# An eight-core cross-attention kernel: VectorE forms the low parts of the keys, a table names a PSUM bank for each use, and the steps stand in another order

## What was changed

- `low_k` moves from GpSimd to VectorE. Its ten instructions are the same subtraction.
- The four PSUM tensors become one, `banks`, of eight. Each use on TensorE has a bank in a table (`MAX_BANK` has two neighbouring ones). `holders` finds for each use which one had the bank before, and `banks_free` waits for the reader of that one.
- All tables of step numbers are new. `END` is 1947. Each queue's order changes with them, those of SyncE and GpSimd too. Some landmarks of TensorE's table (element, step: before, after): second chunk of `first_keys` 122, 164; `project_q` of element 0 219, 122; last step of `project_q` of element 1 350, 271; first step for the maxima 460, 503; first `scores` 718, 697; `denominators` of elements 0, 3, 5, 7: 790, 1224, 1520, 1782 before and 769, 1206, 1477, 1717 after; last `project_out` 2009, 1927.
- The keys of the fourth element get a semaphore of their own, `k_fourth`, since their DMAs no longer all stand behind those of the third. The first `reciprocals` no longer waits for all values to be copied and for all `rest_of_k`.

The number of matmuls, vector, scalar and GpSimd instructions and DMAs, and their sizes, stay as they were. Every engine's instructions are the same but for the ten that move.

```diff
-LD_X = ((35,), (102,), (296,), (337,), (535,), (684,), (751,), (1001,))
+LD_X = ((14,), (41,), (103,), (233,), (428,), (571,), (649,), (776,))
-LD_WK = ((7, 12, 16, 21),)
-LD_WK_IP = ((26,),)
-LD_WQ = ((53,),)
-LD_OBJ = ((172,),)
+LD_WK = ((0, 10, 5, 14),)
+LD_WK_IP = ((23,),)
+LD_WQ = ((19,),)
+LD_OBJ = ((62,),)
-LD_WO = ((412,),)
+LD_WO = ((78,),)
-HI_WK = ((58, 62, 89, 94),)
-HI_TXT = ((50, 67, 85, 143),)
-HI_WQ = ((196,),)
-HI_WIP = ((131,),)
+HI_WK = ((42, 58, 78, 153),)
+HI_TXT = ((39, 66, 141, 145),)
+HI_WQ = ((98,),)
+HI_WIP = ((126,),)
-LO_WK = ((90, 95, 99, 103),)
-LO_TXT = ((55, 73, 107, 149),)
-LO_WIP = ((152,),)
+LO_WK = ((47, 64, 154, 170),)
+LO_TXT = ((68, 158, 162, 166),)
+LO_WIP = ((140,),)
-FIRST_AT = ((96, 122, 148, 161),)
+FIRST_AT = ((73, 164, 176, 189),)
-Q_AT = ((219, 229, 255), (327, 340, 350), (413, 422, 451), (554, 564, 578), (627, 656, 670), (819, 833, 882), (938, 952, 1145), (1208, 1248, 1325))
+Q_AT = (
+    (122, 131, 141), (202, 227, 271), (333, 344, 378), (439, 467, 494), (555, 594, 620), (686, 714, 744), (805, 910, 928), (1090, 1105, 1186),
+)
-END = 2030
+END = 1947
...
-        a_ps = ps("a_ps", [P, 2, 512], F32)
-        b_ps = ps("b_ps", [P, 2, 512], F32)
-        r_ps = ps("r_ps", [P, 2, 512], F32)
-        t_ps = ps("t_ps", [P, 2, 512], F32)
+        banks = ctx.enter_context(nc.psum_tensor("banks", [P, 8, 512], F32))
...
+def holders(order, banks):
+    latest, before = {}, {}
+    for use in order:
+        name, b, x = use
+        mine = banks[name][b][x]
+        before[use] = []
+        for bank in mine:
+            if bank in latest and (latest[bank], bank) not in before[use]:
+                before[use].append((latest[bank], bank))
+            latest[bank] = use
+    return before
...
             def scores_for_max(b, a):
-                if a > 0 or b > 0:
-                    pe.wait_ge(max_done, 5 * b + a)
+                banks_free("maxima", b, a)
             def scores(b, u):
-                if n >= 2:
-                    pe.wait_ge(exp_done, n - 1)
+                banks_free("scores", b, u)
...
-            def low_k(_, t):
-                pool.wait_ge(k_mid, t + 1)
-                nc.gpsimd.tensor_tensor(k_view(2, t), k_shape(rest[:, t % 2, :], t), k_view(1, t), ALU.subtract).then_inc(k_lo, 1)
+            def low_k(_, t):
+                dve.wait_ge(k_mid, t + 1)
+                nc.vector.tensor_tensor(k_view(2, t), k_shape(rest[:, t % 2, :], t), k_view(1, t), ALU.subtract).then_inc(k_lo, 1)
```

More of the change, by code:

```diff
@@ L600, in r_bank_free, with banks_free @@
-            def r_bank_free(name, x):
-                before, _, x = r_turn[name, 0, x][1]
-                if before == "ip":
-                    pe.wait_ge(k_rest, KT_IP + x + 2)
-                elif before == "late":
-                    pe.wait_ge(k_rest, KT_LATE + x + 1)
-                elif before == "value":
-                    pe.wait_ge(v_cast, x + 1)
+            def banks_free(name, b, x):
+                for (before, b, x), held in HOLDER[name, b, x]:
+                    if before == "first":
+                        pe.wait_ge(k_rest, FIRST_BANK[0][0].index(held) + 1)
+                    elif before == "ip":
+                        pe.wait_ge(k_rest, KT_IP + x + 1)
+                    elif before == "small":
+                        pe.wait_ge(small_copied, 1)
+                    elif before == "order":
+                        pe.wait_ge(k_rest, KT_SMALL + 1)
+                    elif before == "late":
+                        pe.wait_ge(k_rest, KT_LATE + x + 1)
+                    elif before == "value":
+                        pe.wait_ge(v_cast, x + 1)
+                    elif before == "project":
+                        pe.wait_ge(q_hi, NC * b + x + 1)
+                    elif before == "maxima":
+                        pe.wait_ge(max_done, G * b + x + 1)
+                    elif before == "turn":
+                        pe.wait_ge(mt_copied, b + 1)
+                    elif before == "scores":
+                        pe.wait_ge(exp_done, PAIRS * b + x + 1)
+                    elif before == "sums":
+                        pe.wait_ge(d_copied, b + 1)
+                    elif before == "spread":
+                        pe.wait_ge(p_done, PAIRS * b + x + 1)
+                    elif before == "attend":
+                        pe.wait_ge(t_copied, NC * b + x + 1)
+                    elif before == "out":
+                        pe.wait_ge(out_done, 2 * b + x + 1)
@@ L646, in small_keys @@
                     pe.wait_ge(load_in[n], 16)
-                t_bank_free("small", 0, 0)
-                bank = t_bank("small", 0, 0)
+                banks_free("small", 0, 0)
+                out = bank("small", 0, 0)
                 for k in range(KC // 2):
@@ L669, in values @@
                 s, at, n = VTILES[v]
-                r_bank_free("value", v)
-                out = r_ps[:, r_turn["value", 0, v][0], :]
+                banks_free("value", 0, v)
+                out = bank("value", 0, v)
                 if s == SMALLS:
@@ L750, in scores @@
             def scores(b, u):
[L751 removed]
+                i = b % R
                 if u == 0:
@@ L1041, in finish @@
                     dve.wait_ge(biased, b + 1)
-                nc.vector.tensor_tensor(xres[:, i, half, :], t_bank("out", b, half)[:, 0:C], xres[:, i, half, :], ALU.add).then_inc(out_done, 1)
+                nc.vector.tensor_tensor(xres[:, i, half, :], bank("out", b, half)[:, 0:C], xres[:, i, half, :], ALU.add).then_inc(out_done, 1)
             run([
```

348 lines of the change are left out of this document (178 added, 170 removed), and 43 rows, old and new, of tables (EXPS, MAX_BANK, NORMALISE, NORMS).

## The computation

```
q = heads(x @ to_q_w)
for segment, (wk, wv) in four segments:
    s = einsum("bhqd,bhkd->bhqk", q, heads(ctx[segment] @ wk)) / sqrt(16)
    h += einsum("bhqk,bhkd->bhqd", softmax(s), heads(ctx[segment] @ wv))
out = merge(h) @ to_out_w + to_out_b + x
```

## Where the time went without the edit

| what | value |
|---|---|
| median of the three runs | 222.5 us |
| profiled execution, slowest core (core 5): first to last instruction | 221.4 us |
| time around that span (222.5 less 221.4) | 1.1 us |
| spans of the eight cores | 213.4 to 221.4 us |
| TensorE busy in that span | 191.3 us (86%) |
| VectorE, ScalarE, GpSimd busy | 145.7, 125.3, 112.1 us |
| DMA | 34.48 MB, 26625 packets |

### Its profile

One profiled execution on the slowest core, in us unless ns is written; L12 is line 12 of the kernel. 1 busy time (PEld: TensorE's weight loads), 2 busy tenths in 40 slices (PEclk: granted clock), 3 DMA queues, 4 the chain that ended last, 5 costly groups with the idle time before them and its releaser, 6 DMA issues.

```text
span 221.4 us, 5098 instructions; the slowest of 8 cores (213.4 to 221.4 us)
## 1 busy us (share of the span) xinstructions
PE 191.3 (86%) x1906; PEld 149.6 (68%) x1906; DVE 145.7 (66%) x263; ACT 125.3 (57%) x301; POOL 112.1 (51%) x166
## 2 busy tenths in 40 slices
PE   0387899999967769899689999999999999989994
PEld 0377889999756545678365976976777657646553
DVE  1627551457644466469847997998886974859752
ACT  3339666860455384686932795577692856631230
POOL 0006899891476214367691367448281534445342
PEclk9999999999987695999979999999999999999999
DMA  6799579786659759469925448653823250402103
GB/s 148 228 299 349 174 197 249 149 252 189 185 141 306 203 146 232 106 177 203 184 55 150 134 128 179 146 193 81 196 95 86 83 150 3 141 18 96 59 4 118
DMA packets 26625, 34.48 MB, mean 156 GB/s; under 512 B 3416, under 2 KB 22608, under 8 KB 26576
## 3 DMA queue, kind: packets, MB, share of 16 engines
q1 hardware_dynamic: 25592, 31.57, 54.5%
q10 hardware_dynamic: 1008, 2.58, 3.7%
HBM read 15.55 MB, written 3.85 MB: 88 GB/s over the span
## 4 chain that ended last, share of the span: by engine, by line
PE 57%; DMA 12%; DVE 11%; issue 5%; ACT 5%; SPq 5%; POOL 2%; ACTq 1%; DVEq 0%; POOLq 0%
PE t_ps L801 8%; PE r_ps L788 8%; PE t_ps L772 7%; PE r_ps L613 7%; PE a_ps L735 5%; DMA q_stack<-q_part 5%; DMA wip_land<-in_wk 5%; PE b_ps L761 5%; DVE p_sb L1035 3%; PE t_ps L814 3%; DVE m_sb L1021 3%; PE t_ps L817 3%; PE t_ps L705 2%; SPq L521 2%; PE t_ps L709 2%
## 5 line engine op out<-in xcount | busy, mean ns | idle before, releaser
L1021 DVE TENSOR_REDUCE m_sb<-a_ps 128x8 f32<-128x616 f32 x80 | 46.0, 616 | 25.9 <-PE a_ps L735 25.7
L1035 DVE TENSOR_TENSOR p_sb<-r_ps,p_sb 120x512 f32<-120x512 f32 x80 | 51.7, 680 | 10.0 <-PE r_ps L788 9.7
L915 ACT ACTIVATE p_sb<-b_ps 120x512 f32<-120x512 f32 x80 | 45.6, 599 | 11.8 <-PE b_ps L761 11.3
L761 PE MATMUL b_ps<-q_stack,k_stack 108*120 108x256 bf16 x160 | 30.2, 285 | 4.4 <-ACT p_sb L915 2.6
L788 PE MATMUL r_ps<-inv_stack,bcast_sb 96*120 96x256 bf16 x160 | 30.7, 287 | 1.8 <-DVE p_sb L1035 1.6
L1111 POOL TENSOR_TENSOR att_lo<-t_raw,att_hi 128x256 fp32r<-128x256 f32 x24 | 17.5, 730 | 26.1 <-ACT t_raw L945 26.1
L735 PE MATMUL a_ps<-k_stack,q_stack 96*128 96x120 bf16 x320 | 24.7, 223 | 2.9 <-issue 1.7
L788 PEld LDWEIGHTS r_ps<-inv_stack,bcast_sb 96*120 96x120 bf16 x160 | 17.4, 135 | 13.2 <-DVE p_sb L1035 8.6
L1067 POOL TENSOR_TENSOR q_rest<-q_rest,q_part 112x256 f32<-112x256 f32 x24 | 18.0, 757 | 14.7 <-ACT q_rest L881 14.5
L761 PEld LDWEIGHTS b_ps<-q_stack,k_stack 108*120 108x120 bf16 x160 | 18.1, 137 | 10.5 <-ACT p_sb L915 5.6
L735 PEld LDWEIGHTS a_ps<-k_stack,q_stack 96*128 96x128 bf16 x320 | 20.0, 102 | 6.3 <-issue 3.8
(11 more groups left out here) (122 smaller groups left out, 403.8 us busy)
## 6 DMA issues: line engine op xcount, KB each, us to landing
q_stack<-q_part SPq DMA_DIRECT2D x48, 168.0 KB, 3.8
xres<-in_x SPq DMA_DIRECT2D x8, 320.0 KB, 3.5
out<-xres SPq DMA_DIRECT2D x8, 320.0 KB, 2.2
x_sb<-in_x_t SPq DMA_DIRECT2D x8, 256.0 KB, 4.1
k_stack<-k_blk SPq DMA_DIRECT2D x24, 78.8 KB, 3.1
k_stack<-k_blk SPq DMA_DIRECT2D x12, 157.5 KB, 4.4
inv_stack<-inv_part SPq DMA_DIRECT2D x24, 64.0 KB, 2.2
q_stack<-m_t SPq DMA_DIRECT2D x8, 126.0 KB
```

Of the source, the lines that this page charges most:

```text
L761: last = nc.tensor.matmul(pair(b_ps, n)[:, h, :], key_slot(b, 2 * u + h), q_stack[:, i, 2 * u + h, :], start=True, stop=True)
L915: nc.scalar.activation(p_pair(n), pair(b_ps, n), ACT.Exp, scale=SCALE).then_inc(exp_done, 1)
L1021: nc.vector.tensor_reduce(dst(first, first + 1), src[:, :, :, at:at + n], AX.X, ALU.max)
L1035: nc.vector.tensor_tensor(p_pair(n), pair(r_ps, n), p_pair(n), ALU.mult).then_inc(p_done, 1)
```

## Measured

Change in run time: -4.7%.

The changed kernel takes **210.9 us** (median of four executions, 210.4 to 211.5) where the one before took 222.4 alongside it: ratio **0.953, 95% interval 0.947 to 0.958**. That is faster by more than 2%, inside the predicted range and 5.6 us under the predicted time.

What follows compares the result with a forecast made beforehand. TensorE, busy for 86% of the span, was taken as the bound, with holes and half clock in the middle. Span 221.4 - 8.1 + 2.8 + 0 - 0.7 = 215.4 us, plus 1.1 gives 216.5 us; range 210.5 to 222.5.

Steps and rivals of the forecast that it cites:

- Packing, -8.1: TensorE's order ends 82 step numbers earlier, at 98.9 ns each: -8.1 us, bounds 0 and -8.9.
- Rival A: TensorE is already full late on, so part of the packing gain is lost: 220.3 us, chance 0.20.
- The start, +2.8: Second key chunk starts at 19.0 us instead of 16.2 because `wip` lands later: +2.8 us, +1.5 to +4.2.
- TensorE has `project_q` of element 0 to do meanwhile: In the start, TensorE does these query steps while the second key chunk's operands come; no size of its own.
- All that follows on TensorE is packed, so this delay stays: After the start, the late second key chunk is carried through to the end: +2.8 us.
- `low_k`, 0: Ten subtractions, 4.8 us on VectorE (3.6 to 7.5), covered by its idle time: 0, bounds -0.6 and +2.
- rival D: VectorE and GpSimd exclude each other, `low_k` makes K tiles 5 us late, half covered: 219 us, chance 0.07.
- Banks and SyncE's queue, -0.7: Of the middle's 13.9 us loss, bank table and earlier loads take away 0.7 us; bounds -5 and +4.
- The two long issues: SyncE DMA issues of 2.67 us at 42.69 and 2.13 at 64.89, usually some 0.6; both gone, 4.8 us.
- rival C: Start not late, SyncE's queue runs free, middle's clock 1.0: 209.6 us, chance 0.15.
- Rival B: Slower through half clock after holes, with a deeper one in the start: up to 8.8 us, 225.3 us, chance 0.08.
- The marks of the end: Later landmarks on TensorE: first `scores` near 75 us, last `project_out` at 211 us.

Runs made afterwards that it cites:

- e9: Kernel before with eight banks (each use takes the one whose reader comes earliest by step number), `low_k` on VectorE, `wo` load at 118: 0.980, 217.2 us.
- e4: Changed kernel with text key weights and tokens loaded in order of use, `den_sb` later, `wip_hi` and `wip_lo` behind the text chunks: 0.947, 211.7 us.
- e7: Changed kernel with e4's tables and the second key chunk ahead of the first `project_q` (number 110 for 164): 0.958, 212.0 us.
- e6: Kernel before with one load moved, `wq` ahead of `wip` in ScalarE's queue: 1.015, 224.5 us.
- e10: Changed kernel with only the load of `wo` moved, to number 375 instead of 78: 0.979, 217.5 us.
- e2: Kernel before with only `low_k` moved to VectorE, at the old numbers: 0.999, 223.2 us.
- e3: Changed kernel with `low_k` moved back to GpSimd at the same numbers: 0.960, 215.4 us.
- e1: Kernel before with eight banks, each use taking the one whose last reader has the earliest step number: 0.981, 219.5 us.
- e12: Changed kernel with the two loads of the small values' weights at 424 and 425 instead of 583 and 589: 0.958, 212.4 us.
- e8: Changed kernel with the small values' step on TensorE moved from 674 to 713, its copy and store later too: 0.971, 215.0 us.
- e11: Changed kernel with its bank table replaced by the rule of e1 (earliest reader by step number): 0.992, 220.2 us.

## Review

### Why the prediction held, and where it did not

The time lay in the range and the sign was right. The sum was not: two terms missed widely, and their errors have opposite signs. Point by point.

**Packing, -8.1: it held.** The test was numbers 1206 to 1927 in under 78 us; they took 204.23 - 131.29 = 72.94 us, 101.2 ns a number (74.6 us forecast). Rival A, TensorE full, falls by the same rows. e9 shows it from the other side: all parts without the order stay at 0.980.

**The start, +2.8: the step failed in its size**, +5.4 on core 0 and +4.4 in the median of the cores at the second chunk, +6.3 by element 1. The part that was worked out with most care held. ScalarE, VectorE and GpSimd in the start of the changed kernel (timeline):

```profile
15.24 1.32 ACT L899 ACTIVATE wip_hi<-wip_land 128x1344 fp32r<-128x1344 f32 x1 [0.53 <-DMA wip_land<-in_wk]
...
14.74 1.21 DVE L1023 TENSOR_TENSOR wq_lo<-wq_land,wq_hi 128x1008 fp32r<-128x1008 f32 x1 [4.31 <-ACT wq_hi L899]
16.59 1.56 DVE L1023 TENSOR_TENSOR wip_lo<-wip_land,wip_hi 128x1344 fp32r<-128x1344 f32 x1 [0.65 <-ACT wip_hi L899]
18.07 0.50 DVE L1014 TENSOR_TENSOR wk_lo<-wk_land,wk_hi 128x336 fp32r<-128x336 f32 x1
18.49 1.25 DVE L1018 TENSOR_TENSOR txt_lo<-txt_land,txt_hi 128x308 fp32r<-128x308 f32 x3
...
14.82 1.71 POOL L1110 TENSOR_TENSOR x_hi<-x_sb,x_hi 64x256 fp32r<-64x256 f32 x1
```

`wip_hi` started at 15.24 us (15.2 forecast), and the second chunk's operands were there at about 18.9 (19.0 forecast): the first of three `txt_lo` began at 18.49 and takes 0.4. But TensorE took the chunk at 21.57. The failed sentence is "TensorE has `project_q` of element 0 to do meanwhile": those three steps began at 16.68, at 0.21 us a matmul where the same ones took 0.12 at 22.12 us in the earlier trace rows. 24 x 0.21 = 5.0 us instead of 2.9, and they are ahead of the chunk. That is the pace of the lower clock level, which this core left only at 21.13 us, where the kernel before had left it at 13.6 to 15.5 (last section). e4 and e7 move what I had held to be the cause, `wip`, and the start stays as late. The late `project_q` has x_lo in it: L1110 on GpSimd began 80 ns behind `wq_lo` on VectorE and took 1.71 us against 0.787 in the median of this kernel, and TensorE waited for just that instruction. That is the pattern of the earlier trace rows once more, now on the critical path. It cost at most 0.6 us: the operation ended at 16.53, and `project_q` also needs `wq_lo`, which ended at 15.95. The Trainium skill (SBUF — State Buffer, Who interferes with whom) gives the rule for it: a VectorE operation with two SBUF inputs contends with a GpSimd one that reads SBUF. The trace agrees.

"All that follows on TensorE is packed, so this delay stays" is borne out in the main: 3.2 to 3.4 us of e6's 3.6 in the timed runs, though its one trace has 1.2, and 4.0 of e10's 5.0.

**`low_k`, 0: it held, at another price than given.** GpSimd's 18.63 us of 20 to 40 us became 14.02, 4.6 less (some 4 forecast). VectorE had room (12.53 us busy of 20). Yet the ten did not take 0.48 us each:

```profile
L1043 DVE TENSOR_TENSOR k_blk<-rest,k_blk x10: 383/687/1326, 35.3 to 72.6; 112x308 bf16<-112x308 f32 x6, 112x280 bf16<-112x280 f32 x3, 112x192 bf16<-112x192 f32 x1
```

7.3 us in all, near the upper bound of 7.5. The exclusion works in both directions. Changed kernel, GpSimd and VectorE around the longest:

```profile
35.03 1.29 POOL L1107 TENSOR_TENSOR x_lo<-x_sb,x_hi 128x512 fp32r<-128x512 f32 x1 [2.19 <-ACT x_hi L907]
...
35.34 2.25 DVE L1043 TENSOR_TENSOR k_blk<-rest,k_blk 112x308 bf16<-112x308 f32 x2 [0.17 <-ACT k_blk L915]
```

The VectorE pair began inside GpSimd's x_lo and took 2.25 us for two. So rival D's mechanism is real and its consequence is not: e2 (0.999) and e3 (0.960, no better than the change) show no cost of it in the time. VectorE had idle time there.

**Banks and SyncE's queue, -0.7: mis-sized by far**, -7.2 in the middle and -1.6 late, 8.8 in medians. The bounds were -5 and +4, so even the bound missed. What the runs put in its place: the late part is banks (e1 and e9 lose 1.4 and 1.6 there instead of 3.7). The two long issues, which made the bound of -5, explain little of the middle: both are of one core, and over the cores SyncE's issues take as long in the changed kernel as before (3.0 and 3.1 us in sum over 0.65 each). From element 1 to 3 every kernel with the old order loses 8.9 to 12.5 us, whatever part of the change it has. With the new order and its own bank table, e3, e4, e7, e10 and e12 lose 3.3 to 5.5, and e8, with one step moved, 8.9. With the new order and another table it is 14.2 (e11). So the larger part comes only with the new order *and* its own bank table. I had costed the banks by the 5.2 us of waits that the earlier trace rows show, in the old order, and not by what an order may lose if banks don't fit it. Mean clock 0.93 was between the forecast's 0.86 and rival C's 1.0.

**Rival C** (209.6 us) is the nearest to the measured 210.9, but not by its mechanism: the start was later than in any case, and SyncE's issues were no shorter on the median core. That the time fell between forecast and C is luck, from +3.5 and -8.1 us of error (6.3 for 2.8, -8.8 for -0.7). **Rival B** named the deeper hole in the start, and that one did cost pace, about 2.1 us (5.0 for 2.9), far from the 8.8 of its account; the middle had less half clock than before and not more.

The marks of the end: first `scores` at 79.0 us, not 75; last `project_out` at 204.2, not 211.

### What to carry to other kernels

When a static order changes together with the buffers behind it, don't price the buffers by the waits that the old order shows: with one rule the same eight banks were 1.9% better than the old order's own use of them, and 3.9% worse than the new order's own (e1, e11). A load placed late can block an engine that only converts it for a later use (e10). A long DMA issue or a hole on the slowest core should be looked for on the others before it is given a price. And a step that "fills a hole" right after an idle stretch should be priced at the pace that TensorE shows after idle stretches, not at that of a busy one.

### What the hardware showed that was not expected

- After a hole of 3.48 us TensorE ran `project_q` at 0.21 us a matmul from 16.68 to 21.06 us and then at 0.12, while the profile's views print a granted clock of 1.00 for that stretch. The trace has no clock record of this core before 21.13 us, and the 1.00 stands for its absence. On the eight cores the first record, at full clock, comes at 17.3 to 21.6 us in the changed kernel and at 13.6 to 15.5 before, where the key matmuls go from 0.257 to 0.142 us each. In e7, core 1, where the record starts earlier, it has 0.52 from 14 to 21 us with the same pace of matmuls. Ahead of the first record, read the pace.
- A DMA issue on SyncE's queue, usually 0.6 us, took 3.79 us in the changed kernel, for `wo`, in the start, where the loads before it were still under way, and 2.8 to 3.7 on the other cores. It did no visible harm there; the x load for element 2 stood behind it:

```profile
11.12 3.79 SPq L485 DMA_DIRECT2D wo_land<-in_wo  x1
16.56 0.33 SPq L495 DMA_DIRECT2D x_sb<-in_x_t  x1
```

- Where VectorE and GpSimd shut each other out, both got longer: two q_part subtractions on GpSimd, 0.67 us each in the median, took 2.99 us together from 50.67 on, beside three VectorE operations with two SBUF inputs.
